# DLRM tower on one core: six lookups of the second samples beside the first samples' Gram units, raw tables at the start, and the last row fill later in the order

### What is the reference?

```python
def reference(r_dense_features, ids, tbl_0, ..., tbl_25, W_top1, b_top1, W_top2, b_top2, W_top3):
    e = jnp.stack([tbl_0[ids[:, 0]], ..., tbl_25[ids[:, 25]]], axis=1)       # (2048, 26, 128)
    sd = jnp.einsum('bfd,bd->bf', e, r_dense_features)
    ss = jnp.einsum('bfd,bgd->bfg', e, e)
    iu, ju = jnp.triu_indices(26, k=1)
    z = jnp.concatenate([r_dense_features, sd, ss[:, iu, ju]], axis=1)
    h = jnp.concatenate([z, r_dense_features], axis=1)                        # (2048, 607)
    h = jnp.maximum(h @ W_top1 + b_top1, 0.0)                                 # (2048, 512)
    h = jnp.maximum(h @ W_top2 + b_top2, 0.0)                                 # (2048, 256)
    return h @ W_top3                                                         # (2048, 1)
```

### What does the change do?

- All ten tables go to places of their own (`table_raw` lies in the space of `table_lo`), so no load waits for a split; six are issued first, then the rest of the ids for the gathers.
- The first pair's ids are loaded once (10 x 256) and spread over the partitions by a small fp32 matmul for each table, instead of five broadcast loads.
- Tables 0, 1 and 3 are looked up raw, in fp32, in the first pair (8 fp32 matmuls instead of 16 fp32r ones), and split after that pair's one-hots.
- Six lookups of the second pair run beside the first pair's Gram units; four of them are parked in the banks of the network's sums.
- Splits of the weights come behind the second pair's one-hots. The first pair's diagonals are read on one DMA queue. The dense features of the first pair are placed after lookup 8 instead of after lookup 1.
- In the last pair the last turn comes behind layer 1's third part, with two Gram units and layer 1's last part behind it.
- Four small matmuls on the identity run twice ahead of the first lookup. GpSimd makes the identity before the first gather.

```diff
...
-STAGINGS = 3
+RAW_AT_FIRST = (0, 1, 3)
+PARKED = (2, 3, 4, 5)
...
+        with nc.sbuf_tensor("table_raw", [TP, X, M, D], fp32) as table_raw:
+            pass
         table_lo = sb("table_lo", [TP, X, M, D], fp32r)
...
+        split_order = [x for x in range(X) if x not in RAW_AT_FIRST] + list(RAW_AT_FIRST)
+        raw = [table_raw[:, x] for x in range(X)]
...
+        def parked(i, x):
+            return i == 1 and x in PARKED
+        def looked_up_in(i, x):
+            at = PARKED.index(x) if parked(i, x) else None
+            return look_ps[x % 2][:] if at is None else mlp_ps[at // 2][:, at % 2, :]
+        def moves_until(i, x):
+            return i * X + x + 1 - (len(PARKED) if (i, x) > (1, PARKED[-1]) else 0)
...
             def load_table(x):
-                a = area_of(x)
-                if x >= STAGINGS:
-                    sp.wait_ge(table_lo_ready, x - STAGINGS + 1)
-                source = table[ON_CHIP[x]].rearrange("(p m) d -> p (m d)", m=M)
+                source = table[ON_CHIP[x]].rearrange("(p m) d -> p m d", m=M)
                 for part in (slice(0, split_at), slice(split_at, TP)):
-                    sp.dma_start(staging[a][part], source[part]).then_inc(table_landed[a], DMA)
+                    sp.dma_start(raw[x][part], source[part]).then_inc(table_landed[x], DMA)
...
-                if w >= IDS_BUFFERS:
+                if w >= BATCHES + IDS_BUFFERS:
...
-                for to, source in diagonals_of(i)[0::2]:
+                for to, source in diagonals_of(i)[0::2 if i else 1]:
...
             sp.dma_start(ids_sb[:, 0:1], ids_p[:, 0:1]).then_inc(ids_landed[0], DMA)
-            load_table(0)
-            load_ids_wide(0)
-            load_table(1)
-            load_table(2)
+            sp.dma_start(ids_first[:], ids_t[:, 0:NS]).then_inc(ids_first_landed, DMA)
+            for x in range(6):
+                load_table(x)
             sp.dma_start(ids_sb[:, 1:], ids_p[:, 1:]).then_inc(ids_landed[1], DMA)
-            load_ids_wide(1)
-            load_table(3)
-            load_ids_wide(2)
-            load_table(4)
-            load_ids_wide(3)
+            load_table(6)
+            load_table(7)
             load_dense(0)
-            load_table(5)
-            load_table(6)
-            load_ids_wide(4)
-            load_table(7)
             load_table(8)
-            load_ids_wide(5)
             load_table(9)
+            for w in range(BATCHES, BATCHES + IDS_BUFFERS):
+                load_ids_wide(w)
             for k in (KT, KT - 1, 0, 1, 2):
                 sp.dma_start(w1[k], w1_rows[k]).then_inc(weights_landed, DMA)
-            load_ids_wide(6)
             sp.dma_start(vectors[:], small).then_inc(weights_landed, DMA)
             sp.dma_start(w2_raw[:], W2.rearrange("(c p) n -> p c n", p=P)).then_inc(weights_landed, DMA)
-            load_ids_wide(7)
...
-                elif c == 8:
-                    pool.wait_ge(table_lo_ready, 8)
-                elif c == 10:
-                    pool.wait_ge(table_lo_ready, 9)
...
+            nc.gpsimd.memset(ident[:], 0.0).then_inc(ident_zeroed, 1)
+            pool.wait_ge(ident_zeroed, 1)
+            nc.gpsimd.affine_select(out=ident[:], in_=ident[:], compare_op=ALU.not_equal, fill=1.0, base=0,
+                                    pattern=[[-1, P]], channel_multiplier=1).then_inc(ident_ready, 1)
             pool.wait_ge(ids_landed[0], DMA)
             for c in range(CHUNKS):
                 gather(c)
-                if c == 0:
-                    nc.gpsimd.memset(ident[:], 0.0).then_inc(ident_zeroed, 1)
-                    pool.wait_ge(ident_zeroed, 1)
-                    nc.gpsimd.affine_select(out=ident[:], in_=ident[:], compare_op=ALU.not_equal, fill=1.0, base=0,
-                                            pattern=[[-1, P]], channel_multiplier=1).then_inc(ident_ready, 1)
             pool.wait_ge(ids_landed[1], DMA)
             for c in range(CHUNKS, PAIRS * ROW_CHUNKS):
...
             def prepare_table(x):
-                act.wait_ge(table_landed[area_of(x)], (x // STAGINGS + 1) * 2 * DMA)
-                copy(table_hi[:, x].rearrange("p m d -> p (m d)"), staging[area_of(x)]).then_inc(table_hi_ready, 1)
+                act.wait_ge(table_landed[x], 2 * DMA)
+                copy(table_hi[:, x], raw[x]).then_inc(table_hi_ready, 1)
...
                     act.wait_ge(gram_ready, i * UNITS)
-                copy(vecs[:, :, G + 1 + x], look_ps[x % 2][:]).then_inc(looked_moved, 1)
+                copy(vecs[:, :, G + 1 + x], looked_up_in(i, x)).then_inc(parked_moved if parked(i, x) else looked_moved, 1)
...
-            prepare_table(0)
-            prepare_table(1)
+            def begin_second_pair():
+                place(1, 0)
+                place(1, 1)
+                turn(1, 0)
+                place(1, 6)
+                place(1, 2)
+                place(1, 3)
+                turn(1, 1)
+                place(1, 7)
+                place_dense(1)
+                place(1, 4)
+                turn(1, 2)
+                place(1, 8)
+                place(1, 5)
+                turn(1, 3)
+                place(1, 9)
+                turn(1, 4)
+                split(0)
+            prepare_table(2)
             for i in range(PAIRS):
-                for x in range(X):
-                    if i == 0 and x + 2 < X:
-                        prepare_table(x + 2)
+                if i == 1:
+                    begin_second_pair()
+                for x in range(X) if i != 1 else ():
+                    if i == 0 and 1 <= x <= 8:
+                        prepare_table(split_order[x])
                     place(i, x)
...
+                    if i == 0 and x == 8:
+                        place_dense(i)
+                if i == 0:
+                    prepare_table(3)
...
             def prepare_table(x):
-                dve.wait_ge(table_hi_ready, x + 1)
-                nc.vector.tensor_tensor(table_lo[:, x].rearrange("p m d -> p (m d)"), staging[area_of(x)],
-                                        table_hi[:, x].rearrange("p m d -> p (m d)").bitcast(fp32),
-                                        ALU.subtract).then_inc(table_lo_ready, 1)
+                dve.wait_ge(table_hi_ready, split_order.index(x) + 1)
+                if x in RAW_AT_FIRST:
+                    dve.wait_ge(looked_up, x + 1)
+                nc.vector.tensor_tensor(table_lo[:, x], raw[x], table_hi[:, x].bitcast(fp32), ALU.subtract).then_inc(table_lo_ready, 1)
             def build_onehot(i, x):
                 n = i * X + x
                 w = n // IDS_BATCH
-                if x % IDS_BATCH == 0:
-                    dve.wait_ge(ids_wide_landed[w % IDS_BUFFERS], (w // IDS_BUFFERS + 1) * DMA)
+                if i == 0:
+                    dve.wait_ge(ids_spread, x + 1)
+                elif x % IDS_BATCH == 0:
+                    dve.wait_ge(ids_wide_landed[w % IDS_BUFFERS], ((w - BATCHES) // IDS_BUFFERS + 1) * DMA)
                 if n >= ONEHOTS:
                     dve.wait_ge(looked_up, n - ONEHOTS + 1)
+                ids = mlp_ps[x % 2][0:TP, 0, :] if i == 0 else ids_wide[0:TP, w % IDS_BUFFERS, x % IDS_BATCH, :]
+                rows_at = row_id[:] if i == 0 else row_ps[:]
                 nc.vector.tensor_tensor(
                     onehot[:, x % ONEHOTS],
-                    ids_wide[0:TP, w % IDS_BUFFERS, x % IDS_BATCH, :].unsqueeze(1).to_broadcast([TP, M, NS]),
-                    row_ps[:].unsqueeze(2).to_broadcast([TP, M, NS]), ALU.is_equal).then_inc(onehot_ready, 1)
+                    ids.unsqueeze(1).to_broadcast([TP, M, NS]),
+                    rows_at.unsqueeze(2).to_broadcast([TP, M, NS]), ALU.is_equal).then_inc(onehot_ready, 1)
...
+            dve.wait_ge(ids_first_landed, DMA)
+            nc.vector.tensor_copy(ids_first_f[:], ids_first[:]).then_inc(ids_first_ready, 1)
             dve.wait_ge(row_ps_ready, 1)
             for x in range(X):
-                prepare_table(x)
+                if x not in RAW_AT_FIRST:
+                    prepare_table(x)
                 build_onehot(0, x)
...
-                    for x in range(4, X):
...
                         build_onehot(i, x)
-                        if i == 1 and x < 7:
-                            split_w1(x - 3, x - 4)
-                        if i == 1 and x == 7:
+                        if i == 1 and x == 9:
+                            for n, k in enumerate((KT - 1, 0, 1, 2)):
+                                split_w1(n, k)
                             dve.wait_ge(w2_hi_ready, 1)
                             nc.vector.tensor_tensor(w2_lo[:], w2_raw[:], w2_hi[:].bitcast(fp32), ALU.subtract).then_inc(w2_lo_ready, 1)
                         if i >= 2 and x == 7:
                             move_y(i - 2)
                     split(i - 1)
+                if i == 0:
+                    prepare_table(0)
+                    build_onehot(1, 0)
+                    prepare_table(1)
+                    build_onehot(1, 1)
```

(184 more changed lines are left out.)

28 lines of the change are left out of this document (11 added, 17 removed).

### What did one profiled run look like?

The page is one execution under the profiler, slowest core; times in us unless marked ns, Lnnn a source line. Parts: engine busy times, 40 slices in busy tenths (PEclk is TensorE's granted clock), DMA queues, the critical chain, the costliest instruction groups (busy, mean ns, idle before and its releaser), DMA issues.

```text
span 369.6 us, 13744 instructions
## 1 busy us (share of the span) xinstructions
PE 324.9 (88%) x6256; PEld 304.8 (82%) x6256; DVE 241.9 (65%) x195; ACT 167.7 (45%) x217; POOL 256.2 (69%) x270
## 2 busy tenths in 40 slices
PE   0655768789999999999999999999999999999785
PEld 0555657678989999999899998988899988998785
DVE  2859973699168953897189925986189917881332
ACT  2236564256414752556334731465335641476011
POOL 5778877778777777777777777777777777770400
PEclk9989999999999999999999999999999999999998
DMA  6998962474427652766258742675247733630320
GB/s 153 245 254 203 273 176 77 151 149 92 107 59 204 119 128 57 161 153 117 77 149 153 103 101 56 207 121 114 73 153 149 122 82 121 154 52 11 103 38 0
DMA packets 39796, 46.33 MB, mean 125 GB/s; under 512 B 20607, under 2 KB 32602, under 8 KB 39740
## 3 DMA queue, kind: packets, MB, share of 16 engines
q1 hardware_dynamic: 25188, 27.29, 30.9%
q0 software_dynamic: 8416, 16.88, 19.9%
q10 hardware_dynamic: 6136, 1.30, 1.7%
HBM read 38.36 MB, written 7.09 MB: 123 GB/s over the span
## 4 chain that ended last, share of the span: by engine, by line
PE 73%; DVE 7%; DMA 6%; issue 5%; ACTq 3%; ACT 2%; SPq 2%; DVEq 0%
PE look_ps L616 36%; PE gram_ps L643 12%; PE mlp_ps L662 11%; PE turn_ps L627 7%; PE mlp_ps L676 5%; DVE onehot L473 5%; DMA dots<-in_dense_t 2%; DMA rows<-in_tbl 2%; ACTq L384 2%; ACT vecs L354 2%; DMA bounce<-products 2%; SPq L308 1%; ACTq L444 1%; DVE w_lo L533 1%; DVE table_lo L462 1%
## 5 line engine op out<-in xcount | busy, mean ns | idle before, releaser
L328 POOL DMA_INDIRECT rows<-in_tbl,ids_sb x256 | 251.3, 981 | 79.6 <-issue 77.5
L473 DVE TENSOR_TENSOR onehot<-ids_wide,row_ps 125x2048 fp32r<-125x2048 int32 x80 | 180.3, 2282 | 29.2 <-PE look_ps L616 27.1
L616 PE MATMUL look_ps<-onehot,table_hi 125*128 125x256 f32 x640 | 164.9, 295 | 29.8 <-DVE onehot L473 19.1
L616 PE MATMUL look_ps<-onehot,table_lo 125*128 125x256 f32 x640 | 158.4, 285 | 0.0
L616 PEld LDWEIGHTS look_ps<-onehot,table_hi 125*128 125x128 f32 x640 | 123.3, 193 | 35.2 <-issue 27.9
L616 PEld LDWEIGHTS look_ps<-onehot,table_lo 125*128 125x128 f32 x640 | 124.0, 194 | 0.4 <-issue 0.4
L354 ACT ACTIVATE vecs<-look_ps 128x256 f32<-128x256 f32 x80 | 54.0, 701 | 112.6 <-PE look_ps L616 55.3
L354 ACT ACTIVATE vecs<-turn_ps 128x512 f32<-128x512 f32 x64 | 81.1, 1267 | 39.4 <-PE turn_ps L627 39.4
L486 DVE COPY products<-gram_ps 128x432 f32<-128x432 f32 x32 | 19.4, 605 | 72.4 <-PE gram_ps L643 72.1
L643 PEld LDWEIGHTS gram_ps<-vecs 128*27 128x27 f32 x4096 | 44.0, 104 | 17.6 <-issue 9.3
L643 PE MATMUL gram_ps<-vecs 128*27 128x27 f32 x4096 | 53.4, 192 | 5.9 <-issue 5.1
(11 more groups left out here) (70 smaller groups left out, 173.1 us busy)
## 6 DMA issues: line engine op xcount, KB each, us to landing
ids_wide<-in_ids_t SPq DMA_DIRECT2D x40, 256.0 KB
bounce<-products SPq DMA_DIRECT2D x7, 864.0 KB, 4.1
rows<-in_tbl,ids_sb POOLq DMA_INDIRECT x256
rows<-in_tbl SPq DMA_DIRECT2D x6, 448.0 KB
products<-in_tbl SPq DMA_DIRECT2D x4, 448.0 KB
dots<-bounce SPq DMA_DIRECT2D x42, 26.0 KB
dots<-bounce ACTq DMA_DIRECT2D x42, 26.0 KB
dots<-in_dense_t SPq DMA_DIRECT2D x8, 128.0 KB
```

The lines of the kernel that those rows point to most:

```text
L328: nc.gpsimd.indirect_dma_start(out=rows[:, buffer, at, :], out_offset=None, in_=table[f], in_offset=bass.IndirectOffsetOnAxis(ap=ids_sb[:, ...
L473: nc.vector.tensor_tensor(onehot[:, x % ONEHOTS], ids_wide[0:TP, w % IDS_BUFFERS, x % IDS_BATCH, :].unsqueeze(1).to_broadcast([TP, M, NS]) ...
L616: last = nc.tensor.matmul(look_ps[x % 2][:], part[:, x, m, :], onehot[:, x % ONEHOTS, m, :], start=(m == 0 and part is table_hi), stop=(m ...
```

### How long did it take before?

| | us |
|---|---|
| three runs | 367.91, 367.31, 367.70 |
| median | 367.7 |
| profiled execution, its own time | 371.4 |
| span of its profile | 369.6 |
| TensorE busy (matmuls) | 324.9 (88%) |
| GpSimd busy | 256.2 (69%) |
| VectorE busy | 241.9 (65%) |
| ScalarE busy | 167.7 (45%) |

### Did it help?

Run time went up by 0.94%.

The changed kernel takes 371.69 us (median of 15 runs, 368.82 to 374.99), the kernel before beside it on the same chip 367.7 us (15 runs, 366.42 to 371.03): a ratio of 1.0094, with a 95% interval from 1.0064 to 1.0124. The change makes the kernel slower, by 3.5 us if one goes by the ratio. Medians are taken over all runs, while the ratios leave out runs more than 1.5% above the fastest of their kernel, so the two need not agree.

What follows compares the result with a forecast made beforehand. VectorE's splits and one-hots bound the front, GpSimd's last gather the end. The front's lead was capped there at 8 us (last move 339.5 instead of 347.7), less a little for slower GpSimd: 360.2 us, between 356.5 and 364.0.

Steps and rivals of the forecast that it cites:

- TensorE 8 to 10 us ahead after the second pair: Front of the kernel: the lead TensorE was expected to have after the second pair, 8 to 10 us.
- 3.7 us of splits: First pair: three table splits of 1.23 us each taken off the front, 3.7 us.
- 4.0 us of waiting: First pair: the wait for the dense features taken off the front, 4.0 us.
- 9.1 us of one-hots moved into idle time: Front: four one-hots of 2.27 us each moved out of the first pair into idle time, 9.1 us.
- The cap at the end: Last pair: the last gather's rows keep its turn from beginning before about 334 us; last move near 339.5 instead of 347.7.
- The guess for the rows: Last pair: the last gather ends at 332.4 us and its rows take a guessed 1.5 us to land.
- 2.2 us of work put ahead of the last turn: Last pair: half a Gram unit and a part of layer 1 go ahead of the last turn, about 2.2 us.
- The tail behind it stays: End of the kernel: the time behind the last move of Gram sums was to stay unchanged.
- The rival named in the forecast: Gather ids behind six tables land 8 us or more late, shifting later gathers; about 369 us, chance of slower 0.08.

### Why was the prediction wrong?

The forecast was 360.2 us and a gain of 7.5; the kernel took 371.69 us against 367.7 and is slower, by 0.94% (0.64 to 1.24%), and in a second comparison on another chip by 0.74% (0.44 to 1.04%).

**The main cause.** The change pulls TensorE and VectorE ahead, and nothing that the second pair gets by DMA comes sooner. At the second pair's first turn the lead is 10 us: 67.49 against 73.85 us by the clock, with six lookups of that pair done instead of four, at 1.9 us each. At the third pair's first turn it is 0.6 us, 114.27 against 114.91 (and 115.49 in a second trace of the changed kernel). In between TensorE stands for 9.0 us instead of 2.7, and runs at a mean granted clock of 0.93 instead of 1.00, which is 3.2 us more for the same work: 9.5 us, nearly all of the lead. It then passes the third to the seventh pair as before (201.6 and 202.2 us, against 202.3, 204.4 and 200.8). That takes the gain away; what makes the kernel slower is, as far as the stages show, the end, 0.8 us in the last pair and 1.1 us in the tail behind it.

**The step that failed: "TensorE 8 to 10 us ahead after the second pair".** The sum added what was taken off the engines (3.7 us of splits, 4.0 us of waiting, 9.1 us of one-hots moved into idle time) and took for granted that every input would then be there earlier by as much. The three terms add up to 16.8 us, and the forecast doesn't say how 8 to 10 comes out of them. One is read too high: ScalarE stood for 3.96 us, but VectorE, the engine that set the pace, for only 2.70 us of it. The lead did appear, about as large as forecast, but a pair early: at the beginning of the second pair's turns, not after it. Of the 9.0 us that TensorE then stands, 4.4 go to one-hots (3.6 of them to late ids), 1.8 to ScalarE's copies of turned rows, 1.7 to gathered rows and 1.1 to a stall with no releaser, in which it stood for its instructions (see the last section); before had 2.0 for one-hots and 0.7 for such a stall. The 1.8 us come from turns placed with little or nothing between them, and no run took them away. The other losses have three causes.

First, the ids of the last two tables of the second pair. SyncE issues their load at 67.95 us, behind the 864 KB write of the first pair's Gram sums, and the one-hots wait 3.92 us, until 74.71. TensorE works 5.56 us of the ten from 70 to 80. In the kernel before, VectorE was full there (10.00 of ten) and this load was early enough.

Second, the rows. GpSimd issues the gathers one every 1.25 us without a break in both kernels, so they come no sooner when TensorE is early: the last one of the second pair's seventh fill starts at 82.8 us after and 82.5 before. In the kernel before each load of 256 KB of ids waited for a one-hot to free its buffer, and three of them were issued over 11.5 us (76.8 to 88.3). With the one-hots built ahead, the buffers are free, and SyncE issues all three within 1.4 us, from 79.53. The view of the DMA queues from 80.7 to 89.6 us (packets, MB, share of 16 engines), before:

```profile
q0 software_dynamic: 262, 0.53, 24.0%
q1 hardware_dynamic: 383, 0.37, 20.4%
```

and after:

```profile
DMA packets 678, 0.66 MB, mean 74 GB/s; under 512 B 32, under 2 KB 678, under 8 KB 678
## 3 DMA queue, kind: packets, MB, share of 16 engines
q1 hardware_dynamic: 678, 0.66, 33.1%
```

q0, the queue of the gathers, has no line after: it moved not one packet in 9 us, while GpSimd went on issuing eight gathers. Rows asked for at 82.77 us landed 9.97 us later:

```profile
82.77 9.97 DMA rows<-in_tbl,ids_sb
```

and the turn waited for them till 92.88. In the second trace of the changed kernel the queue stands for 2.4 us from 81.0 and 4.1 us from 86.6, and the turn waits 2.45 us. From 80.7 to 89.6 us the gathers' queue moved 0 and 0.07 MB in these two traces and 0.53 MB in the kernel before; with the same three loads spaced and nothing else changed it moved 0.46 MB. So the loads in a row hold the gathers. By the Trainium skill ("DMA: Bandwidth & Descriptors", section "Queues, rings and completion order"), an engine takes turns, packet by packet, between the queues that have work for it. By that rule the gathers would have kept a share while the loads ran, if their queue had work; these 9 us show none, and the measurement decides. Whether the gathers' packets were held or were not yet made isn't shown.

Third, TensorE's clock. Behind idle time of 2.05, 3.60 and 1.69 + 1.05 us the granted clock is at half, 1.2 instead of 2.4 GHz: from 53.8 to 57.3 us, 77.7 to 81.2 and 94.8 to 98.2, the last two after the second pair's first turn. The windows of ten from 50 us show 0.83, 1.00, 0.89, 0.94 and 0.83, where before has 1.00 in each from 50 to 110 us (a second trace of it was at half from 56.1 to 59.5 and 69.7 to 76.6 us, and at 0.99 in the stretch compared here). The Trainium skill ("TensorE: Matmul & The Clock Gate", section "What's actually happening") describes these two levels and an engine that must be active to hold the higher one. The trace agrees.

What the first two are worth was tried by taking them away. With the ids loaded ahead of the write, the one-hots no longer waited, but rows took 12.63 us to land, the turn waited 8.37 us, and the kernel was at 1.0044 of before (1.0004 to 1.0084), an interval that meets that of the whole change. With the loads spaced again the turn came at 91.46 us without waiting for rows, but the held-back ids came 4.05 us late for the third pair, TensorE stood another 5.22 us in a Gram unit for instructions that were fetched late, and the ratio was 1.0134 (1.0066 to 1.0202). With both, the turn came 6 us earlier, 2.9 us of lead survived the pair in the one trace, and the runs still gave 1.0088 (1.004 to 1.0136). So the wait for ids goes when its cause goes, and the wait for rows goes or shrinks (2.1 us were left with both), but neither is the bound by itself: another wait, most of them on a transfer, stands behind it. That the second pair's transfers together are what bounds it once the engines are early is the reading that fits all of these runs; no run kept the lead, so it isn't shown.

**The cap at the end: the rows of the last gather were to limit the last turn, and the last move to come near 339.5 us instead of 347.7.** It never came to that, as no lead was left by then. The guess for the rows was good (in the kernel before the last packet of this gather started at 333.7 us). The last gather started at 330.11 us instead of 331.04, the last turn came at 340.72 instead of 339.94 and had no wait for its rows, and the last move came at 348.48. TensorE was the limit there, in both kernels; in the changed one it was busy for 24.80 of the 25 us from 316 to 341. Whether the cap would hold with the lead in hand wasn't seen.

**The tail hangs on the second Gram unit, not on the last turn.** The forecast counted 2.2 us of work put ahead of the last turn as a gain. But behind the first two units of the last pair stand a write of half the sums and eight reads of them, which SyncE must finish before it can write the other half. The new order puts parts of layer 1 ahead of the second unit, and so delays that write: from the last pair's first turn to the move of the second unit it is 24.9 us in two traces of the changed kernel, and 24.1 in three of the kernel before. With the old order put back it is 24.1 us, and the ratio 1.0059 (1.0022 to 1.0096) instead of 1.0094 and 1.0074, a difference inside the intervals. With the new order alone in the kernel before it is 24.5 us, and the kernel is slower, at 1.0063 (1.0025 to 1.0101). The last unit stands close behind, though: SyncE is free for the second write at 349.50 and 350.85 us in the two traces of the changed kernel, and the last unit is moved out by 349.09 and 350.79. So an earlier second unit would by itself gain 0.4 us there at most.

**The tail itself is longer.** "The tail behind it stays" was off by about 1.1 us: from that move to the end 29.0 and 29.1 us, against 28.2, 27.6 and 28.0 in three traces of the kernel before. The two writes of Gram sums in it take 3.54 and 3.46 us instead of 2.90 and 2.66; part of that comes back in the issue of ScalarE's reads behind them, 3.1 us instead of 3.6 to 4.0. With the new order alone in the kernel before the tail was 28.9 us too, with fast writes (2.81 and 2.53 us) but 5.2 us instead of 4.3 to 4.6 between them, so part of it may be the order's. The layout in memory isn't the reason: the kernel before with the changed kernel's places wrote in 2.90 and 2.73 us and took 1.0001 of before. Why the writes are slower stays open.

**The sum.** Against the traces of before: about 0 left at the third pair (means of two traces after and three before, 114.9 and 115.0), -0.6 in the middle pairs, +0.8 in the last pair and +1.1 in the tail. The last two, 1.9 us, stand out of the scatter of their own stage; the two ratios give 3.5 and 2.7 us. The rest can't be told from single traces: the middle pairs, which the change leaves alone, took 202.3, 204.4 and 200.8 us in the three of before.

**The rival named in the forecast**, gather ids late behind six tables and a time of 369 us, did not occur: the last gather started 0.9 us earlier. The time went to the other side by another way. The forecast asked what the added loads would delay, and not what the earlier one-hots would release.

### What carries over to other kernels?

A lead gained on the engines is worth what the next transfers allow: before counting it, list what each later stage gets by DMA, when each is issued and what makes it wait, and shift only those that the change shifts. A wait for a free buffer also spaces the loads behind it; work done ahead of its time frees the buffers together, and the loads then go out in a bunch that can hold up what other queues bring, here gathered rows for 9 us and the engine's own instructions. For a change at the end of a kernel, follow the tail back to the instruction that it hangs on, here the second of four Gram units, and see that nothing is put ahead of that one.

### What did the runs show of the hardware?

- Three loads of 256 KB, each spread to all partitions, issued within 1.4 us, moved 74 GB/s, and in that time the queue of indirect gathers moved nothing for 9.1 us. In executions of the same kernel the pause differs: 9.1 us in one, 2.4 and 4.1 us in another. With the loads spaced the gathers' queue moved 0.46 MB in the same 8.9 us.
One such packet started when TensorE had done 2,711 instructions in the two traces where broadcast loads were under way at that point, and at 2,477 and 2,481 in the changed kernel.
- The same write of 3,456 B from each of 128 partitions takes 2.5 to 2.9 us in the kernels with the old front and 3.2 to 3.8 us in those with the new one, each packet about 140 ns in both; in one trace of each kernel the packets start over 2.05 us instead of 1.34.
- GpSimd issues a gather every 1.25 us, 0.94 us busy and 0.30 us of issue, whether its packets move or not.
